# A new order for the counting stage, the first head and the tail of a graph layer with mixture-of-experts attention

## The chip, the cores and the metric

The kernel runs on one core of one Trainium2 chip. The metric is the device time of one execution in microseconds; several executions are made and the median counts. "us" below is microseconds.

## The reference

1250 tokens of width 1024 go through a graph layer (40,000 edges, sorted by destination, and a self loop for each node) and then through one transformer layer with 16 heads of width 64 whose value and output weights are chosen among 8 experts, and a feed-forward part of width 512. The core of it:

```
h = einsum('nd,od->no', layernorm(x), W) + b
deg = zeros(num_nodes).at[row].add(1.0)              # row, col: edges and self loops
norm = deg[row]**-0.5 * deg[col]**-0.5
x = x + segment_sum(norm[:, None] * h[col], row)

src = layernorm(x)
q, k = rope(einsum('bsd,hdp->bhsp', src, Wq)), rope(einsum('bsd,hdp->bhsp', src, Wk))
gv, go = gate(src, Wsel_v), gate(src, Wsel_o)        # sigmoid, the best 2 of 8 experts
v = einsum('bsd,bhse,hedp->bhsp', src, gv, Wv)
att = softmax(einsum('bhsp,bhtp->bhst', q, k) / sqrt(64))
o = einsum('bhst,bhtp->bhsp', att, v)
y = ln1(src + einsum('bhsp,bhse,hepd->bsd', o, go, Wo))
out = x + ln2(y + relu(y @ W1 + b1) @ W2 + b2)
```

## The kernel before

**Tiles and halves.** The tokens are 10 tiles (NT) of 125 (T). Every fp32 operand of a matmul is split into two fp16 numbers, a high half and a low half (what is left after the high one), and each product is three matmuls: high by high, high by low, low by high. As a rule ScalarE (ACT) makes the high half, and VectorE (DVE, activations) or GpSimd (POOL, weights) subtracts it for the low half. Each engine has one instruction stream of its own, written by hand in the order in which it is to run; semaphores tie the streams together. An instruction that must wait holds up all that stand behind it on its engine.

**Counting (0 to 265 us).** The kernel makes the dense matrix of edge counts, block by block: block b is the 125 destination nodes of tile b, in five windows of 25 (VB is 5). For 128 edges at a time (a chunk; one column of the edge table) DVE writes two one-hot tiles, of the source (`hot_src`, L978, 256 wide) and of the destination in its window (`hot_key`, L980, 128 wide), and PE multiplies one by the other into the window's sums (`count`, L1700). Ten pairs of buffers form a ring; `hot_ready` and `hot_used` are its semaphores. Of each window the first six chunks are a fixed part (FIXED is 30 one-hots), the rest come in rounds of ten, in a loop whose number of rounds the plan gives, a small table that was worked out from the sorted edges. So both engines read numbers of the plan into registers: `rounds_of` (L651) two for each block, and on DVE `firsts_of` (L656) five, the first chunk of each window, one instruction each:

```
def firsts_of(engine, b):
    return [engine.value_load(plan[0:1, VB * b + v:VB * b + v + 1], min_val=0, max_val=NCH - 1) for v in range(VB)]
```

At a block's end PE closes the sums (L1761), ACT takes them out, and SyncE sends them to DRAM (a_dram) and back with another layout. DVE then adds the self loop (`add_self`, L991), ACT makes the high half (L1395), DVE the low half (`a_low`, L996). `block_keys` (L985) makes the destination keys of the next block.

**Work set among the one-hots.** Between its one-hots DVE does the low half of the turned, normalised tile (`low_of_turned`, L972), the scale of the next tile, and in block 0 the low halves of the weight chunks. PE turns tile b+1 (`turn_tile`, L1691), multiplies tile b-1 by W in eight steps of six matmuls (`transform`, L1716, after two matmuls for the bias, L1710) and adds up the degrees of block b-2. ACT takes the raw products out (L1362) and the bank is then free for the next tile. The numbers of the one-hots behind which this work stands are written into the code:

```
parts = {2: 0, 7: 1, 11: 2, 15: 3, 19: 4, 23: 5}     # PE: one-hot number: transform step
TRANSFORM_LOW = (2, 8, 14, 20, 24)                   # DVE, block 0: low halves of weight chunks 3 to 7
```

The eight chunks of W (wg) come through two staging buffers: POOL issues the DMA (L802), ACT makes the high half (L1400), DVE the low half (L916), and only then the buffer takes the chunk after next.

**End of counting, aggregation and gates (to 424 us).** POOL splits the gate weights (`split`, three steps, L779, L783, L785) after `a_lo_ready >= NT`. The degrees give the scale factors, DVE makes the low halves of the scaled h (L1081), and PE aggregates tile by tile (L1786, L1798). Of each tile DVE adds the input, normalises it, makes the turned tile's low half (L972), and goes through the gates (sigmoid, `choose_best`, `choose_second`); PE computes the gates' logits from the turned tile (L1812).

**Heads.** Each of the 16 heads projects q and k (L1894), computes values of all experts (L1911) that DVE weighs by the gates, turns q and k (L1929), makes rough scores for the maxima (L1945) that PE turns (L1953) and ACT takes together with gates that came by DMA (L1560, L1609), then scores (L1964, L1965), exponentials, the weighted sum (L1980), its turning (L1989), and the output product (L1876). Meanwhile the weights of the next head are split: ACT the high half and a scaled copy, POOL the low half (L819, L826). The order on each engine comes from tables, `first_tensor_order`, `first_vector_order` and `first_scalar_order` for head 0, and `tensor_order`, `vector_order` and `scalar_order` for heads 1 to 15.

**Tail (from 2784 us).** `tail_order` is one list for all engines, of which each does its own part: the last head's output products ("output"), norm statistics on ACT (L1632, L1635, L1638), "scaled" on DVE (L1303 to L1305), "add" (L1313), "turn" on PE (L2025), the hidden product (L2038), its relu (L1657, L1659), the second product (L2060), then the last norm. The MLP weights are split on POOL, those of W1 in the last head, those of W2 from 2816 to 2839 us.

## Time and profile before

| what | value |
|---|---|
| median of the runs (lowest, highest) | 2938.77 us (2938.3, 2944.26) |
| the profiled execution's own time | 2939.79 us |
| its span | 2938.0 us |
| mean granted TensorE clock | 0.989 of full speed |
| PE busy | 2800.2 us (95%), 20209 matmuls |
| DVE busy | 1951.0 us (66%), 4509 |
| ACT busy | 1332.8 us (45%), 2609 |
| POOL busy | 404.0 us (14%), 286 |
| head 0 | 423.7 to 563.7 us, PE busy 128.9 of 140.0 |
| head 1 | 563.7 to 709.0 us, PE busy 143.7 of 145.3 |
| ACT, tail: statistics of a tile; high half; both relus | 2.5 us; 1.0; 1.3 |
| ACT, one pass over a 128x1024 weight chunk | 1.06 us |

"Busy" is the time in which an engine worked on instructions; what a queue does for itself (register loads, waits, issuing DMAs) is not in it. Idle time before an instruction is put down to what ended it: the work of another engine, a DMA, or "issue" where the profile shows nothing that it waited for. The shares of the page are means over all stages; the rows further down are taken stage by stage.

### The profile page before, as it was taken

The page shows a single profiled execution, that of the slowest core. Times are in us where ns is not written, and L with a number is a line of the kernel's source. Part 1 is how long each engine was busy: PE and PEld are TensorE (multiplying, and loading weights), DVE is VectorE, ACT ScalarE, POOL GpSimd, SP SyncE. Part 2 cuts the span into 40 slices and gives each one's busy share as a digit, 9 for nine tenths or more (in the row PEclk, how much of TensorE's full clock was granted, in tenths as well). Part 3 has the DMA queues.
Part 4 walks back from the last instruction along what each step waited for, and adds up shares of the span by engine and source line. Part 5 has one row for each costly group of instructions (what it writes and reads, how often), then busy time and mean ns, then how long its engine had stood idle before and what let it go on. Part 6 is the DMA issues. An engine that isn't in the chain of part 4 may idle for free.

```text
span 2938.0 us, 53714 instructions
## 1 busy us (share of the span) xinstructions
PE 2800.2 (95%) x20209; PEld 1610.7 (55%) x20209; DVE 1951.0 (66%) x4509; ACT 1332.8 (45%) x2609; POOL 404.0 (14%) x286
## 2 busy tenths in 40 slices
PE   4888988999999999999999999999999999999998
PEld 2444555555555555555555555555555555555544
DVE  7786786666666657575757575757575757575775
ACT  3343454535353535353535353535353536262554
POOL 1001012111110101010101010101020202020340
PEclk9998999999999999999999999999999999999999
DMA  4231226203030303030303030303030303030354
GB/s 134 83 83 51 85 96 117 77 20 82 20 82 20 82 20 82 20 81 20 82 18 83 16 86 15 86 15 86 15 86 15 86 15 86 15 86 15 93 103 115
DMA packets 94386, 181.66 MB, mean 62 GB/s; under 512 B 8450, under 2 KB 56118, under 8 KB 94012
## 3 DMA queue, kind: packets, MB, share of 16 engines
q1 hardware_dynamic: 46300, 121.19, 14.1%
q10 hardware_dynamic: 43664, 41.61, 6.0%
q0 software_dynamic: 4176, 15.49, 2.7%
q8 instruction: 165, 2.70, 0.4%
q14 instruction: 81, 0.66, 0.1%
HBM read 160.98 MB, written 22.40 MB: 62 GB/s over the span
## 4 chain that ended last, share of the span: by engine, by line
PE 83%; DVE 8%; ACT 3%; issue 3%; DVEq 2%; DMA 1%; ACTq 0%; POOL 0%; POOLq 0%
PE ps L1911 28%; PE ps L1876 27%; PE ps L1894 7%; PE ps L1980 4%; PE ps L1964 3%; PE ps L1965 3%; PE ps L1945 3%; PE ps L1786 2%; PE ps L2060 2%; DVE h_hi L978 2%; DVE h_lo L980 2%; PE ps L2038 1%; ACT pT L1553 1%; PE ps L1716 1%; DVE pT L1227 1%
## 5 line engine op out<-in xcount | busy, mean ns | idle before, releaser
L1876 PE MATMUL ps<-wo_hi,og_hi 128*128 128x512 f16 x1280 | 485.5, 379 | 2.0 <-DVE arena L1313 1.4
L1911 PE MATMUL ps<-wqkv_hi,xT_hi 128*128 128x512 f16 x1280 | 485.4, 379 | 0.0
L1911 PE MATMUL ps<-wqkv_lo,xT_hi 128*128 128x512 f16 x1280 | 485.3, 379 | 0.0
L1911 PE MATMUL ps<-wqkv_hi,xT_lo 128*128 128x512 f16 x1280 | 485.1, 379 | 0.0
L1876 PE MATMUL ps<-wo_hi,og_lo 128*128 128x512 f16 x1280 | 485.0, 379 | 0.0
L1876 PE MATMUL ps<-wo_lo,og_hi 128*128 128x512 f16 x1280 | 485.0, 379 | 0.0
L1551 ACT ACTIVATE p<-ps,consts 125x500 f32<-125x500 f32 x400 | 269.3, 673 | 278.4 <-PE ps L1965 167.3
L1227 DVE TENSOR_TENSOR pT<-p,pT 125x500 f16<-125x500 f32 x400 | 313.7, 801 | 95.3 <-ACT pT L1553 94.6
L826 POOL TENSOR_TENSOR wo_lo<-stage,wo_hi 128x1024 f16<-128x1024 f32 x64 | 136.2, 2128 | 1407.0 <-ACT stage L1586 1406.9
L1233 DVE SCALAR_TENSOR_TENSOR arena<-ps,arena 125x512 f32<-125x512 f32 x312 | 213.8, 686 | 147.3 <-PE ps L1876 147.2
L1553 ACT ACTIVATE pT<-ps,consts 125x500 f16<-125x500 f32 x400 | 269.7, 674 | 0.0
L819 POOL TENSOR_TENSOR wqkv_lo<-stage,wqkv_hi 128x640 f16<-128x640 f32 x120 | 173.7, 1448 | 564.6 <-ACT stage L1574 564.6
L1195 DVE TENSOR_TENSOR vprod<-ps,gv 125x512 f32<-125x512 f32 x160 | 110.3, 690 | 169.8 <-PE ps L1911 167.5
L1894 PE MATMUL ps<-wqkv_hi,xT_hi 128*128 128x128 f16 x1280 | 220.3, 219 | 0.0
L1894 PE MATMUL ps<-wqkv_hi,xT_lo 128*128 128x128 f16 x1280 | 220.1, 219 | 0.0
L1894 PE MATMUL ps<-wqkv_lo,xT_hi 128*128 128x128 f16 x1280 | 220.0, 219 | 0.0
L1220 DVE TENSOR_REDUCE mx<-ps 125x1 f32<-125x1000 f32 x160 | 190.8, 1192 | 27.8 <-PE ps L1945 27.8
L1911 PEld LDWEIGHTS ps<-wqkv_hi,xT_lo 128*128 128x128 f16 x1280 | 125.2, 98 | 151.3 <-issue 0.3
L1876 PEld LDWEIGHTS ps<-wo_hi,og_lo 128*128 128x128 f16 x1280 | 124.8, 98 | 151.9 <-issue 0.6
L1964 PE MATMUL ps<-qkT 128*128 128x250 f16 x800 | 193.3, 272 | 12.3 <-ACT qb L1560 6.4
L1539 ACT ACTIVATE qkT<-ps 128x250 f16<-128x250 f16 x160 | 58.6, 378 | 317.2 <-PE ps L1929 317.2
L1911 PEld LDWEIGHTS ps<-wqkv_hi,xT_hi 128*128 128x128 f16 x1280 | 125.2, 98 | 136.6 <-issue 0.3
(271 smaller groups left out, 5021.0 us busy)
## 6 DMA issues: line engine op xcount, KB each, us to landing
go_b<-goT_dram ACTq DMA_DIRECT2D x160, 250.0 KB, 4.7
stage<-wqkv SPq DMA_DIRECT2D x120, 320.0 KB, 3.0
stage<-wo SPq DMA_DIRECT2D x64, 512.0 KB, 3.9
xb<-x SPq DMA_DIRECT2D x20, 448.0 KB
a_dram<-h_hi SPq DMA_DIRECT2D x10, 560.0 KB
h_lo<-a_dram SPq DMA_DIRECT2D x10, 560.0 KB
x_dram<-xb SPq DMA_DIRECT2D x10, 500.0 KB
x_dram<-rowvecs POOLq DMA_DIRECT2D x10, 500.0 KB, 20.5
```

The costliest lines, as they stand in the source:

```text
L819: pool.tensor_tensor(wqkv_lo[:, c, :], stage[:, c % 2, 0:WQKV], wqkv_hi[:, c, :], ALU.subtract)\
L826: pool.tensor_tensor(wo_lo[:, c - KD, :], stage[:, c % 2, :], wo_hi[:, c - KD, :], ALU.subtract)\
L1220: chain.done(dve.tensor_reduce(mx[:, 0:1], ps[0:T, 0:2, 0:4 * T], mybir.AxisListType.XY, ALU.max))
L1227: dve.tensor_tensor(pT_lo[:, j % 2, 2 * u:2 * u + 2, :, 0:T], p_block(j, u), pT_hi[:, j % 2, 2 * u:2 * u + 2, :, 0:T], ALU.subtract).then_ ...
L1233: dve.scalar_tensor_tensor(into, ps[0:T, 6 + n % 2, :], 1.0 / (SQ * SW), into, ALU.mult, ALU.add)\
L1551: act.activation(p32[:, n % 2, :], scores, ACT.Exp, bias=consts[0:T, C_LNP:C_LNP + 1], scale=1.0 / (SQ * SQ * P ** 0.5))
L1553: act.activation(pT_hi[:, j % 2, 2 * u:2 * u + 2, :, 0:T], scores.rearrange("p (t s c) -> p t s c", t=2, s=CH), ACT.Exp, bias=consts[0:T, ...
L1876: last = pe.matmul(ps[:, 6 + half, :], o_part_[:, j % 2, k, a, :], w_part[:, k, half * HALF:(half + 1) * HALF], start=(k == 0 and o_part_ ...
L1894: last = pe.matmul(ps[:, 2 + i % 2, 0:2 * P], x_part[:, k, i, :], w_part[:, k, 0:2 * P], start=(k == 0 and x_part is xT_hi and w_part is w ...
L1911: last = pe.matmul(ps[:, values_bank(h, i), :], x_part[:, k, i, :], w_part[:, k, 2 * P:WQKV], start=(k == 0 and x_part is xT_hi and w_part ...
L1964: pe.matmul(into, qkT[:, 1, 2 * u + a, :], qkT[:, 0, CH * j:CH * (j + 1), 0:T], start=True, stop=False)
L1980: last = pe.matmul(ps[:, AV, base + first:base + 2 * P + 1], part[:, j % 2, t, a, :], vt[:, t, first:2 * P + 1], start=(t == 0 and part is ...
```

## The change

- **Loads.** `firsts_of` becomes one call that loads five registers at once and checks no bounds. On DVE the five numbers of the next block are loaded after one-hot 26 (before: after the loop), the two of `rounds_of` after one-hot 28 (before: after the keys).
- **DVE's places in a block.** The turned tile's low half from one-hot 4 to 9, `a_low` from 12 to 15, the scale from 16 to 22. Weight chunk 1's low half is made after the walk (the plan's last steps) instead of ahead of it, chunk 2's after the keys of block 0, and chunks 3 to 7 at 2, 12, 18, 24, 28.
- **PE's places.** Transform steps 0 to 6 at one-hots 4, 7, 11, 15, 19, 23, 27, only step 7 after the turned tile; the degrees at 29. The last transform has the degrees inside it.
- **ACT, start.** The first tile's high half ahead of that of weights chunk 4 (the fifth).
- **POOL.** The split of the gate weights waits for nine self-additions instead of ten low halves.
- **Gates stage.** On even tiles the turned tile's low half stands ahead of `choose_best` on DVE.
- **Head 0.** New order tables for PE, DVE and ACT.
- **Last head and tail.** ACT makes the high half and the scaled copy of the MLP weights (`high_mlp`): W1's chunks in the split slots 0 to 7 of the last head, W2's as "weights" in the tail's list; POOL only subtracts. In the tail's list the outputs stand further ahead.

Of the order tables the diff shows one line before and one after, of PE's in head 0.

```diff
 SUM_BANKS = (VB + 1) // 2
-TRANSFORM_LOW = (2, 8, 14, 20, 24)
+TRANSFORM_LOW = (2, 12, 18, 24, 28)
...
-                ("turn", 0, 7), ("values", 0, 4), ("turn", 0, 8), ("turn", 0, 9), ("rough", 0, 0), ("values", 0, 5),
+                ("turn", 0, 8), ("turn", 0, 9), ("rough", 0, 0), ("values", 0, 4), ("rough", 0, 1), ("values", 0, 5),
...
-            then("output", 0), then("statistics", 0), then("output", 1), then("statistics", 1), then("scaled", 0)
-            then("turn", 0), then("add", 0), then("output", 2)
+            then("output", 0), then("statistics", 0), then("output", 1), then("statistics", 1), then("add", 0)
+            then("output", 2), then("scaled", 0), then("add", 1), then("output", 3), then("turn", 0), then("add", 2)
             for t in range(1, 5):
                 then("statistics", t + 1), then("scaled", t), then("turn", t), then("halves", t - 1)
-                then("add", t), then("output", t + 2)
-            then("add", 5), then("output", 7), then("add", 6, 7)
+                then("output", t + 3), then("add", t + 2)
+            then("add", 7)
             for n in range(4):
-                then("hidden", n), then("statistics", n + 6), then("scaled", n + 5), then("turn", n + 5)
+                then("hidden", n), then("statistics", n + 6), then("weights", n), then("scaled", n + 5), then("turn", n + 5)
                 then("halves", n + 4), then("relu", n), then("hidden low", n)
...
         def firsts_of(engine, b):
-            return [engine.value_load(plan[0:1, VB * b + v:VB * b + v + 1], min_val=0, max_val=NCH - 1) for v in range(VB)]
+            _, values = nc.values_load_multi_w_load_instructions(
+                plan[0:1, VB * b:VB * (b + 1)], engines=[engine], min_val=0, max_val=NCH - 1,
+                skip_runtime_bounds_check_because="a first chunk is clamped to the chunks there are")
+            return values
         @block.sync
...
             pool.dma_start(sel_stage, wsel).then_inc(sel_in, 16)
-            pool.wait_ge(a_lo_ready, NT)
+            pool.wait_ge(a_self, NT - 1)
             pool.wait_ge(sel_in, 16)
...
                 pool.wait_ge(mlp_in[c % 2], 16 * (c // 2 + 1))
-                split(w1_hi[:, c, :], w1_lo[:, c, :], stage[:, c % 2, 0:F], mlp_split, SPLIT * c)
+                pool.wait_ge(mlp_split, SPLIT * c + 2)
+                pool.tensor_tensor(w1_lo[:, c, :], stage[:, c % 2, 0:F], w1_hi[:, c, :], ALU.subtract).then_inc(mlp_split, 1)
             pool.wait_ge(o_ready, PER_HEAD * H + LATE)
...
                 pool.wait_ge(mlp_in[c % 2], 16 * (c // 2 + 1))
-                split(w2_hi[:, c - KD, :], w2_lo[:, c - KD, :], stage[:, c % 2, :], mlp_split, SPLIT * c)
+                pool.wait_ge(mlp_split, SPLIT * c + 2)
+                pool.tensor_tensor(w2_lo[:, c - KD, :], stage[:, c % 2, :], w2_hi[:, c - KD, :], ALU.subtract)\
+                    .then_inc(mlp_split, 1)
             for t in range(NT):
...
                     .then_inc(wg_split, 1)
-            for k in range(2):
-                low_of_transform(k)
+            low_of_transform(0)
             dve.wait_ge(spans_spread, 1)
...
             dve.tensor_copy(walk[:, 6:7], walk_i[:, :]).then_inc(walk_ready, 1)
-            low_of_transform(2)
+            low_of_transform(1)
             dve.wait_ge(walk_turned, 1)
...
             block_keys(0)
+            low_of_transform(2)
             following = rounds_of(dve, 0)
-            firsts = firsts_of(dve, 0)
+            firsts = firsts_of(mybir.EngineType.DVE, 0)
             for b in range(NT):
...
                     one_hot(slot, firsts[v] + s, v, b % 2)
-                    if number == 4:
+                    if number == 9:
                         low_of_turned(b, 0, 6)
-                    if number == 12 and b >= 2:
+                    if number == 15 and b >= 2:
                         a_low(b - 2)
-                    if number == 16 and b + 1 < NT:
+                    if number == 22 and b + 1 < NT:
                         scale_of_tile(b + 1)
...
                         low_of_bias()
+                    if number == 26 and b + 1 < NT:
+                        upcoming = firsts_of(mybir.EngineType.DVE, b + 1)
+                    if number == 28 and b + 1 < NT:
+                        following = rounds_of(dve, b + 1)
                 if b + 1 < NT:
                     block_keys(b + 1)
-                    following = rounds_of(dve, b + 1)
                 with dve.Fori(0, rounds) as i:
...
                         one_hot(slot, column, v, b % 2)
-                if b + 1 < NT:
-                    firsts = firsts_of(dve, b + 1)
+                firsts = upcoming
                 if b >= 1:
...
                 sigmoid(t - 1)
-                if t == NT - 1:
+                early = t % 2 == 0 or t == NT - 1
+                if early:
                     low_of_turned(t, NT, 4)
                 choose_best(t - 1)
-                if t < NT - 1:
+                if not early:
                     low_of_turned(t, NT, 4)
...
             high_of_transform(3)
+            high_of_turned(0, 0, 6)
             high_of_transform(4)
             tile_statistics(1)
-            high_of_turned(0, 0, 6)
             for k in range(5, KD):
...
                         load_gates(j + 2)
+                def high_mlp(c):
+
+                    if c == 0:
+                        act.wait_ge(values_ready, NT * H)
+                    act.wait_ge(mlp_in[c % 2], 16 * (c // 2 + 1))
+                    act.wait_ge(mlp_split, SPLIT * c)
+                    hi = w1_hi[:, c, :] if c < KD else w2_hi[:, c - KD, :]
+                    staged = stage[:, c % 2, 0:F] if c < KD else stage[:, c % 2, :]
+                    act.activation(hi, staged, ACT.Copy, scale=SW).then_inc(mlp_split, 1)
+                    act.wait_ge(mlp_split, SPLIT * c + 1)
+                    act.activation(staged, staged, ACT.Copy, scale=SW).then_inc(mlp_split, 1)
+
                 for what, j, n in scalar_order() if h else first_scalar_order():
...
                         high_projections(n)
+                    if what == "split" and n < KD and h + 1 == H:
+                        high_mlp(n)
             act.wait_ge(b1_ready, 1)
...
                     statistics(norm_number(what, n), fin[n % 5])
+                if what == "weights":
+                    if n == 0:
+                        act.wait_ge(o_ready, PER_HEAD * H + LATE)
+                    high_mlp(KD + n)
                 if what == "halves":
...
                     last.then_inc(deg_ready, 1)
-            parts = {2: 0, 7: 1, 11: 2, 15: 3, 19: 4, 23: 5}
+            parts = {4: 0, 7: 1, 11: 2, 15: 3, 19: 4, 23: 5, 27: 6}
             pe.wait_ge(zeros_ready, 1)
...
                         transform(b - 1, range(parts[number], parts[number] + 1))
-                    if number == 25 and b >= 2:
+                    if number == 29 and b >= 2:
                         degrees(b - 2)
...
                 if b >= 1:
-                    transform(b - 1, range(6, KD))
-            transform(NT - 1)
+                    transform(b - 1, range(7, KD))
+            transform(NT - 1, range(0, 3))
             degrees(NT - 2)
+            transform(NT - 1, range(3, 7))
             degrees(NT - 1)
+            transform(NT - 1, range(7, KD))
             pe.wait_ge(many_found, 1)
...
```

How the streams look now, at three places. The first is DVE's stream from the end of the fixed part of block 1 to the end of its loop (h_hi is `hot_src`, h_lo `hot_key`; the plan is what TENSOR_LOAD reads). Before, at the end of the fixed part:

```order
L980 TENSOR_SCALAR h_lo<-h_hi,keys 125x128
L978 ISA
L978 TENSOR_SCALAR h_hi<-h_hi,edges 125x256
L980 ISA
L980 TENSOR_SCALAR h_lo<-h_hi,keys 125x128
L985 TENSOR_SCALAR keys<-edges 125x328
L651 TENSOR_LOAD plan
L651 ISA x2
L651 TENSOR_LOAD plan
L651 ISA x2
```

and at the loop's end:

```order
L980 TENSOR_SCALAR h_lo<-h_hi,keys 125x128
L1039 REGISTER_ALU
L1039 COMPARE_AND_BRANCH
L656 TENSOR_LOAD plan
L656 ISA x2
L656 TENSOR_LOAD plan
L656 ISA x2
L656 TENSOR_LOAD plan
L656 ISA x2
L656 TENSOR_LOAD plan
L656 ISA x2
L656 TENSOR_LOAD plan
L656 ISA x2
L991 TENSOR_TENSOR h_lo<-h_lo,consts 125x125
```

In the change, from one-hot 26 on:

```order
L985 TENSOR_SCALAR h_lo<-h_hi,keys 125x128
L656 TENSOR_LOAD plan
L983 ISA
L983 TENSOR_SCALAR h_hi<-h_hi,edges 125x256
L985 ISA
L985 TENSOR_SCALAR h_lo<-h_hi,keys 125x128
L983 ISA
L983 TENSOR_SCALAR h_hi<-h_hi,edges 125x256
L985 ISA
L985 TENSOR_SCALAR h_lo<-h_hi,keys 125x128
L651 TENSOR_LOAD plan
```

```order
L651 ISA x2
L651 TENSOR_LOAD plan
L651 ISA x2
L983 ISA
L983 TENSOR_SCALAR h_hi<-h_hi,edges 125x256
L985 ISA
L985 TENSOR_SCALAR h_lo<-h_hi,keys 125x128
L990 TENSOR_SCALAR keys<-edges 125x328
L1048 UNCONDITIONAL_BRANCH
L1048 ISA
```

and the loop's end:

```order
L985 TENSOR_SCALAR h_lo<-h_hi,keys 125x128
L1048 REGISTER_ALU
L1048 COMPARE_AND_BRANCH
L996 TENSOR_TENSOR h_lo<-h_lo,consts 125x125
```

Five loads with two register instructions behind each became one load without any, it moved from the loop's end to one-hot 26, and the two others moved from behind the keys (L985 before, L990 now) to one-hot 28.

The second is PE's stream at the end of a block (L1761, now L1788, closes the sums; L1691, now L1718, turns the next tile; L1716, now L1743, is the transform). Before:

```order
L1761 MATMUL ps<-h_hi,h_lo 128x1 x5
L1691 MATMUL ps<-consts,xb 128x125 x8
L1716 MATMUL ps<-arena,xT_hi 128x512 x4
L1716 MATMUL ps<-arena,xT_lo 128x512 x2
L1716 MATMUL ps<-arena,xT_hi 128x512 x4
L1716 MATMUL ps<-arena,xT_lo 128x512 x2
```

In the change:

```order
L1788 MATMUL ps<-h_hi,h_lo 128x1 x5
L1718 MATMUL ps<-consts,xb 128x125 x8
L1743 MATMUL ps<-arena,xT_hi 128x512 x4
L1743 MATMUL ps<-arena,xT_lo 128x512 x2
```

One transform step stands behind the turned tile where there were two; the other is now at one-hot 27.

The third is ACT's stream in the tail, one round of the second half of the list, in the change:

```order
L1655 ACTIVATE summed,mean<-arena 125x1024
L1658 ACTIVATE summed,square<-arena,mean 125x1024
L1661 ACTIVATE std<-square,consts 125x1
L1615 ACTIVATE wo_hi<-stage 128x1024
L1617 ACTIVATE stage<-stage 128x1024
L1363 ACTIVATE xT_hi<-ps 128x8x125
L1684 ACTIVATE h<-ps,b1c 128x500
L1686 ACTIVATE hT_hi<-ps,b1c 128x4x125
```

The rows with `wo_hi<-stage` and `stage<-stage` are the high half and the scaled copy of a chunk of W2, between the statistics of a tile and the high half of another; before, no row stood there, and POOL made both.

## Rows read from the trace of the kernel before

**Rows 1.** Waits of PE, 0 to 420 us: line, awaited line: us in total, times, longest.

```profile
PE ps L1700 <- DVE h_lo L980: 22.1, 20, 2.5
...
PE ps L1710 <- ACT xT_lo L1362: 8.7, 9, 1.3
```

**Rows 2.** Waits of DVE, 24 to 275 us: the same columns.

```profile
DVE h_hi L978 <- issue: 22.7, 11, 5.2
DVE h_lo L991 <- issue: 19.2, 8, 2.7
```

**Rows 3.** Timeline of DVE, one block: start, us, operation [idle before <-releaser].

```profile
142.90 0.29 DVE L991 TENSOR_TENSOR h_lo<-h_lo,consts 125x125 f32<-125x125 f32 x1 [2.12 <-issue]
...
158.68 0.29 DVE L978 TENSOR_SCALAR h_hi<-h_hi,edges 125x256 f16<-125x256 f16 x1 [1.68 <-issue]
...
165.03 0.29 DVE L991 TENSOR_TENSOR h_lo<-h_lo,consts 125x125 f32<-125x125 f32 x1 [2.67 <-issue]
```

**Rows 4.** Plan loads in DVE's queue, block 0: ns least/median/most, first and last start.

```profile
L651 DVEq TENSOR_LOAD <-plan x2: 299/301/303, 49.4 to 50.0; - x2
...
L656 DVEq TENSOR_LOAD <-plan x5: 298/304/310, 53.8 to 56.2; - x5
```

**Rows 5.** Timeline of PE: transform steps and four counts in the middle of a block.

```profile
149.48 1.03 PE L1716 MATMUL ps<-arena,xT_hi 128*128 128x512 f16 x4
...
150.78 0.60 PE L1700 MATMUL ps<-h_hi,h_lo 125*128 125x256 f16 x4
151.22 1.03 PE L1716 MATMUL ps<-arena,xT_hi 128*128 128x512 f16 x4
```

**Rows 6.** Timeline of all engines at the start of counting.

```profile
29.64 0.29 DVE L978 TENSOR_SCALAR h_hi<-h_hi,edges 125x256 f16<-125x256 f16 x1 [5.21 <-issue]
...
32.23 0.53 POOL L802 DMA_DIRECT2D arena<-wg  x1 [9.77 <-DVE arena L916]
...
35.96 1.06 ACT L1400 ACTIVATE arena<-arena 128x1024 f16<-128x1024 f32 x1 [5.07 <-DMA arena<-wg]
```

**Rows 7.** Timeline at the end of counting.

```profile
248.53 0.28 DVE L991 TENSOR_TENSOR h_lo<-h_lo,consts 125x125 f32<-125x125 f32 x1
...
259.38 0.29 DVE L991 TENSOR_TENSOR h_lo<-h_lo,consts 125x125 f32<-125x125 f32 x1 [3.86 <-DMA h_lo<-a_dram]
...
266.50 4.06 POOL L785 TENSOR_TENSOR wsel_lo<-arena,wsel_hi 128x2048 f16<-128x2048 f32 x1
...
267.35 3.76 DVE L1081 SCALAR_TENSOR_TENSOR h_lo<-xT_hi,dis,h_hi 125x512 f16<-125x512 f32 x1 [0.20 <-ACT h_hi L1449]
271.03 0.74 DVE L1081 SCALAR_TENSOR_TENSOR h_lo<-xT_lo,dis,h_hi 125x512 f16<-125x512 f32 x1
```

**Rows 8.** Timeline in the aggregation, tile 2.

```profile
320.06 1.20 DVE L972 SCALAR_TENSOR_TENSOR xT_lo<-ps,xT_hi 128x1000 f16<-128x1000 f32 x1
...
321.52 0.37 PE L1812 MATMUL ps<-wsel_hi,xT_hi 128*128 128x256 f16 x1 [2.82 <-DVE xT_lo L972]
```

**Rows 9.** Head 0: a wait of PE (423 to 566 us), then the timeline.

```profile
PE ps L1964 <- ACT qb L1560: 5.9, 1, 5.9
...
467.38 0.36 ACTq L1609 DMA_DIRECT2D goT_dram<-goT  x1
...
480.81 0.38 ACT L1560 ACTIVATE qb<-ps 65x250 f16<-65x250 f16 x1 [12.37 <-issue]
```

**Rows 10.** Timeline in the tail.

```profile
2792.17 1.91 PE L2025 MATMUL ps<-consts,arena 125*128 125x125 f32 x8 [4.11 <-DVE arena L1305]
...
2816.47 0.37 PE L2038 MATMUL ps<-xT_hi,wqkv_hi 128*128 128x500 f16 x1 [0.83 <-issue]
...
2831.32 3.07 DVE L1304 SCALAR_TENSOR_TENSOR arena<-arena,mean,gv 125x1024 f32<-125x1024 f32 x1
...
2843.97 0.37 PE L2038 MATMUL ps<-xT_hi,wqkv_hi 128*128 128x500 f16 x1 [0.24 <-ACT hT_hi L1659]
```

**Rows 11.** The page's second part: granted TensorE clock in 40 slices of 73.5 us.

```profile
PEclk9998999999999999999999999999999999999999
```

112 lines of the change are left out of this document (56 added, 56 removed).

## The prediction

> **What bounds the kernel now.** I read the waits of TensorE (PE) and VectorE (DVE) first, stage by stage. The program falls into counting (0 to 265 us: one-hot columns made by DVE, counted by PE), aggregation with the gates (to 424), sixteen heads of about 145 us, and the tail. In the heads PE is the bound and the change leaves the orders of heads 1 to 15 alone, so the room is in the other stages. In counting PE waits for one-hots 22.1 us and for ScalarE's copies of the raw sums 8.7 us [rows 1]. DVE is idle there too, and only because its own queue issues something else: 22.7 and 19.2 us are marked "issue" [rows 2]. The timeline shows where: DVE runs without a gap through a block, except after the keys and at the loop's end; the block lasts from 142.90 to 165.03, 22.13 us [rows 3]. In those gaps its queue loads plan numbers into registers, two (rounds) and five (first chunks) [rows 4]. So DVE sets the pace of counting, and a load in a gap costs its full length.
>
> **Counting, loads.** Loads start 0.60 us apart [rows 4]: two are 1.2 us, five are 3.0. The five show as 2.4 us of idle time (19.2 over 8 blocks [rows 2]), so the queue was about 0.6 to 0.7 us ahead of the engine. The two show whole, because the keys are waited for first. The change makes the five one load (the order shows one row and no register arithmetic) and moves all of them behind one-hots 26 and 28, where the queue is ahead. Removed per block: 1.2 + 2.4 = 3.6. Put back: 1.2 - 0.7 = 0.5 for the two, 0.1 for the one load of five numbers. That one's length is not in this trace: it lies between one load (0.3 busy, 0.6 apart) and five (3.0), and I take the nearer end, one load, since one instruction does it. 3.0 us per block, nine boundaries: **-27.0**.
> The covered part may also be larger: if the queue gets further ahead among plain one-hots than at the loop's end, the 0.5 goes too, 4.5 us more in all. The Trainium skill (Advanced Engine Details and Errata, Sequencer and Instruction Queues) gives VectorE a queue of eight and says that further instructions are queued while one runs; eight at half of a pair's 0.36 us would be 1.4 us ahead and the sum 2888 us. This trace shows about 0.7 [rows 2, 4].
>
> **Counting, does PE keep up?** A transform step of six matmuls takes 1.30 us (149.48 to 150.78), four counts 0.44 [rows 5]. A block asks PE for 8 steps (10.4), 40 counts (4.4), the bias (0.4), and about 1.6 for eight transposes, degrees and closing matmuls: 16.8 us, against 22.1 - 3.0 = 19.1 for DVE. Seven steps now lie among the 30 fixed one-hots and only one after the turned tile, so the raw sums leave PE's path earlier and its 8.7 us of waiting [rows 1] should go. DVE's long operations stand further apart (a low half at 9, 15, a scale at 22), under PE's steps. No extra time, no extra gain: DVE stays the bound.
>
> **Start.** The first one-hot starts at 29.64 after 5.21 us of loads [rows 6]. The second weights chunk's low half (about 1.2 us, and a wait for its high half) leaves the path ahead of the walk, and the third one covers loads. From the rows I work out a first one-hot at about 24.2: -5.4. But the chunks are a chain: a DMA lands 3.7 us after its issue (32.23 to 35.96), ScalarE's high half takes 1.06 [rows 6], the low half 1.2, and only then the buffer is free. Followed through the new places (2, 12, 18, 24, 28), high half 7 ends near 40.4 and the bias rows near 42.5, while DVE reaches one-hot 26, where it needs them, near 40.1: +2.4. Bounds: 0 and +4. Net **-3.0**. The swap of the first tile's high half with the fifth chunk's costs nothing: chunk 4 is needed at one-hot 12, over 2 us later.
>
> **End of counting.** The last block's sums come back by DMA at 259.38. After them POOL splits the gate weights, and while its subtraction runs (266.50, 4.06 us) DVE's first low half takes 3.76 us, where the next takes 0.74 [rows 7]. PE waits for it. The split now starts after self-addition 9 of ten, at 248.53 in this trace, and its three steps (4.06 and two shorter ones) are over by 257, inside DVE's idle 3.86 us and before anything urgent. Saved: 3.0. The degrees are now placed inside the last transform, so the chain to the scale factors starts when the last low half is ready, not after all 8 steps: 1.5. **-4.5**, between 0 and -6.
> At its new place the subtraction can hold the low half of block 8 instead: up to 3 us, of which a wait of 1 us would reach PE at the first degrees. The Trainium skill (SBUF — State Buffer, Who interferes with whom) says that a VectorE instruction with two inputs in SBUF contends with a GpSimd one that reads SBUF, and one of them blocks for the whole instruction; by it this 1 us is lost and the sum is 2893. The stretched 3.76 us here agrees with it [rows 7].
>
> **Aggregation.** On even tiles the low half waits behind the choice of the best expert: it starts at 320.06, and PE stands 2.82 us for it before the logits at 321.52 [rows 8]. Five operations of 0.46 us stand between; ahead of them it starts 2.3 us earlier. Tiles 2, 4 and 6 save about 2.7 (its slow restart too), 1.9 and 1.9; at tile 8 the next thing on the path is DVE's own addition for tile 9, up to 0.4 later, and nothing is saved. Odd tiles wait for ScalarE, so they keep their order. **-6.0**.
>
> **Head 0.** PE waits 5.9 us for the turned maxima, since ScalarE waits for a DMA (issued 467.38) and takes them at 480.81 [rows 9]. In the new order one value product moves from before the last two turns to after them, so the last turn and this DMA come about 5 us earlier. The same PE work lies before the wait in both. The DMA shares the engines with ten additions into x1, so it may not land 5 us earlier. Bounds 0 and -8 (with the two smaller waits). **-4.0**.
>
> **Last head and tail.** ScalarE takes the first two steps of each MLP weight split. In the last head these stand in slots that hold the same work in other heads: 0. In the tail PE idles 4.11 us before the first transposes; the fourth output now fills 2.6 of it, but must wait for an addition behind the scaling, so about 1.6 is won until the first hidden product. Then four rounds take from 2816.47 to 2843.97, 6.9 us each, with DVE stretched by POOL (3.07 us at 2831.32 for one pass over a tile) [rows 10]. I followed them with ScalarE's new 2 us per chunk: statistics 2.5, split 2.0, high half 1.0, relu 1.3, together 6.8 us per round, so one bound takes the place of the other. After hidden product 4 nothing is changed. Bounds +4 and -8. **-1.5**.
>
> **Sum.** -27.0 - 3.0 - 4.5 - 6.0 - 4.0 - 1.5 = -46.0, so the profiled execution (span 2938.0, time 2939.79, 0.03% above the median) goes to 2893.8 and the median of 2938.8 to 2892.8. I give 2893.
>
> **Rivals.**
> 1. *PE takes over in counting.* 16.8 of work, plus the waits that it shows now (8.7 / 9 and 22.1 / 9 = 3.4 us per block [rows 1]) is 20.2 us. If the two engines keep missing each other like that, a block saves 1.9 instead of 3.0: 10 us less, 2903. For it: both are close. Against: the steps are spread and the ring holds ten one-hots. 0.17.
> 2. *The loads stay uncovered.* Where DVE's queue stands at a slot's semaphore it is not ahead: 1.8 put back instead of 0.6, 11 us less, 2904. With the one load as long as five, 2.4 more per block: about 2925. 0.10 and 0.03.
> 3. *The loads are covered whole* (above): 2888 or a little under. 0.12.
> 4. *ScalarE is too slow in the last head and the tail*, or the new order of head 0 wins nothing: 8 us less, 2901. 0.06.
> 5. *Slower: PE's clock falls.* In the counting slices (the first four) the granted clock is 0.9, 0.9, 0.9 and 0.8 of 2.4 GHz [rows 11]. PE's waits there shift; were it granted 1.2 GHz for the stage, its 16.8 us become 33, above DVE's 22.1, and nine blocks cost 100 us more, 3020 in all. It decides once the stage's mean clock is under 16.8 / 22.1 = 0.76. Against: the change takes waits away. 0.02.
>
> **Numbers.** Forecast 0.48 (its own range 2886 to 2899), the rivals as given, 0.02 for no effect at all. A measurement can tell 0.2% (5.9 us) from no change. Faster by more than that: all but rival 5, part of rival 2's long load and the last 0.02: 0.95. Same 0.02, slower 0.03. The range takes in rivals 1 to 4 except the long load: 2880 to 2908.
>
> **What would show it.** A block (from one self-addition to the next) of about 19.1 us; DVE's "issue" idle down from 41.9 to about 10; one load row of five numbers per block, short; no wait of PE for the raw sums; a wait at the bias rows in block 0; DVE's first low half after the degrees at 0.74; PE's wait for the even low halves gone; the maxima of head 0 taken about 4 us earlier against the head's start; hidden product 4 about 2 us earlier against the end of head 15. Wrong would be: a block above 20 us, PE waiting for nothing while DVE waits for slots (rival 1), or loads that still show as gaps (rival 2).

## The result and the profile after

The changed kernel takes 2910.1 us in the median (2908.98 to 2912.74, four runs) against 2941.5 for the kernel before on the same footing, a ratio of 0.9895 with a 95% interval of 0.9878 to 0.9912: 31 us faster, between 26 and 36. The forecast was 46, and the measured time lies outside its range of 2880 to 2908. The profiled execution has a span of 2908.6 us, 29.4 less than before.

The gain by stages, from the two timelines (the start of the first one-hot, of self-additions 0 and 8, of the first aggregation matmul, and of the first q-k projection of heads 0, 1 and 15):

| stretch | before | after | difference | forecast |
|---|---|---|---|---|
| up to the first one-hot | 29.64 | 25.53 | -4.1 | -5.4 |
| first one-hot to self-addition 0 (blocks 0 and 1) | 47.96 | 47.14 | -0.8 | -3.6 |
| self-addition 0 to 8 (blocks 2 to 9) | 170.93 | 161.66 | -9.3 | -21.0 |
| to the first aggregation matmul | 23.30 | 20.67 | -2.6 | -4.5 |
| aggregation and gates | 151.79 | 145.50 | -6.3 | -6.0 |
| head 0 | 139.86 | 135.17 | -4.7 | -4.0 |
| heads 1 to 14 | 2069.80 | 2069.31 | -0.5 | 0 |
| last head and tail | 304.72 | 303.62 | -1.1 | -1.5 |

Nearly all that is missing is missing in the counting blocks. Of the waits of VectorE (DVE) between 24 and 275 us, those that answer to [rows 2] and what stands beside them now (us in total, times, longest):

```profile
DVE h_hi L983 <- issue: 14.9, 18, 1.4
...
DVE h_hi L983 <- PE ps L1727: 4.2, 6, 1.0
DVE h_hi L983 <- DVE keys L990: 4.0, 9, 0.5
DVE h_lo L1013 <- ACT h_lo L1432: 2.9, 1, 2.9
...
DVE h_lo L985 <- issue: 0.7, 3, 0.3
```

"Issue" fell from 41.9 to 15.6 us where about 10 was forecast, and DVE now waits for slots of TensorE (PE): 4.2 us against 0.5. The 2.9 us are the stall at the bias rows (`low_of_bias`, L1013). PE's own waits, 0 to 420 us, beside [rows 1]:

```profile
PE ps L1727 <- DVE h_lo L985: 20.2, 17, 4.3
...
PE ps L1737 <- ACT xT_lo L1371: 7.0, 9, 1.3
...
PE ps L1752 <- DVE aT_lo L1001: 1.7, 1, 1.7
```

The wait for the raw sums (L1737, was L1710) is still there, 7.0 of 8.7 us. One block of DVE in the timeline, to be laid beside [rows 3]:

```profile
113.62 0.28 DVE L996 TENSOR_TENSOR h_lo<-h_lo,consts 125x125 f32<-125x125 f32 x1
...
127.11 0.28 DVE L983 TENSOR_SCALAR h_hi<-h_hi,edges 125x256 f16<-125x256 f16 x1 [0.72 <-issue]
...
128.89 0.29 DVE L983 TENSOR_SCALAR h_hi<-h_hi,edges 125x256 f16<-125x256 f16 x1 [0.97 <-issue]
...
130.02 0.28 DVE L983 TENSOR_SCALAR h_hi<-h_hi,edges 125x256 f16<-125x256 f16 x1 [0.44 <-DVE keys L990]
...
133.61 0.28 DVE L996 TENSOR_TENSOR h_lo<-h_lo,consts 125x125 f32<-125x125 f32 x1
```

It lasts 19.99 us, not 19.1: the load of five numbers leaves a gap of 0.72 us behind one-hot 26, the two others one of 0.97 behind one-hot 28, 1.69 where 0.6 was forecast. The load itself, by line (ns least/median/most), beside [rows 4]:

```profile
L656 DVEq TENSOR_LOAD <-plan x10: 599/1188/1192, 24.8 to 207.7; - x10
```

Five numbers in one instruction take 1.19 us, four times what one number takes. Three of the ten take 0.60, and they are the same three in every kernel that has this load behind one-hot 26: those of blocks 0, 4 and 8, whose numbers begin at places 0, 20 and 40 of the plan, the only multiples of four among the ten. Why that halves the time no run shows. Four of the eight blocks of the stretch take 20.0 us like this one. Three others with loads take 20.96, 21.54 and 20.45; the last has no loads and takes 18.75. The end of counting, beside [rows 7]:

```profile
238.67 4.07 POOL L788 TENSOR_TENSOR wsel_lo<-arena,wsel_hi 128x2048 f16<-128x2048 f32 x1
238.94 5.11 DVE L1001 TENSOR_TENSOR aT_lo<-h_lo,aT_hi 125x1250 f16<-125x1250 f32 x1 [4.33 <-ACT aT_hi L1404]
...
253.53 0.75 DVE L1089 SCALAR_TENSOR_TENSOR h_lo<-xT_hi,dis,h_hi 125x512 f16<-125x512 f32 x1 [1.13 <-ACT h_hi L1458]
```

The 3.76 us low half is 0.75 now; the low half of block 8, 1.46 us by itself, took 5.11 beside POOL's subtraction, and PE waited 1.7 us for it.

Head 0, timeline, beside [rows 9]:

```profile
442.08 0.36 ACTq L1630 DMA_DIRECT2D goT_dram<-goT  x1
...
455.35 0.38 ACT L1569 ACTIVATE qb<-ps 65x250 f16<-65x250 f16 x1 [12.22 <-issue]
```

From the head's start (423.62 and 400.50) the DMA is issued 2.2 us earlier, the maxima are taken 2.3 us earlier, and PE waits 2.6 us for them instead of 5.9.

### The profile page after: what moved, and what is told of

The parts are those of the page before. It is cut to its first block, busy times and chain, and to the rows that moved or that the text cites. A ratio compares the mean times of both kernels' runs of the same rounds, so it can differ in the third digit from the quotient of the medians.

```text
span 2908.6 us, 53598 instructions
## 1 busy us (share of the span) xinstructions
PE 2785.6 (96%) x20209; PEld 1607.8 (55%) x20209; DVE 1939.5 (67%) x4509; ACT 1348.7 (46%) x2633; POOL 378.5 (13%) x262
## 4 chain that ended last, share of the span: by engine, by line
PE 84%; DVE 7%; ACT 4%; issue 3%; DMA 1%; DVEq 1%; POOL 0%; ACTq 0%; POOLq 0%
PE ps L1905 28%; PE ps L1940 28%; PE ps L1923 7%; PE ps L2009 4%; PE ps L1993 3%; PE ps L1994 3%; PE ps L1974 3%; PE ps L2089 2%; PE ps L1743 1%; PE ps L1815 1%; PE ps L2067 1%; DVE h_lo L985 1%; DVE h_hi L983 1%; ACT pT L1562 1%; PE ps L1718 1%
## 5 line engine op out<-in xcount | busy, mean ns | idle before, releaser
L1940 PEld LDWEIGHTS ps<-wqkv_lo,xT_hi 128*128 128x128 f16 x1280 | 125.2, 98 | 136.1
```

The source lines that it names most:

```text
L1940: last = pe.matmul(ps[:, values_bank(h, i), :], x_part[:, k, i, :], w_part[:, k, 2 * P:WQKV], start=(k == 0 and x_part is xT_hi and w_part ...
```

## Experiments

Times of single executions are given by stretch, since the stages are separate in the trace; a whole kernel is compared only where it was timed in rounds.

**1. The loads alone.** The kernel before with the new `firsts_of` and the new places of the two loads on DVE, nothing else.

> The kernel before with DVE's loads alone changed: one load of five numbers after one-hot 26, the two others after one-hot 28. In the changed kernel the one load lasts 1.19 us, 0.72 of it uncovered, and the two show 0.97. Theory A (price: the load is long and hardly covered): the same 0.72 and 0.97 stand here, a block goes from 22.1 and 21.6 us to about 20.2, eight blocks and a bit, -12 to -15 us in all against the kernel before. Theory B (PE sets the new pace, so what the spread of PE's work does matters most): without the spread PE's waits for the raw sums stay, blocks stay at 21 or more, -5 us or less.

2937.0 us, ratio 0.9985 (0.9976 to 0.9995): 4 us less in all, of which the stretch from self-addition 0 to 8 has no part. It took 172.28 us, 1.4 more than before; the first one-hot came 3.0 us earlier. The loads' gaps are about as in the changed kernel, but other waits took their place (DVE, 73 to 246 us):

```profile
DVE h_hi L981 <- issue: 12.7, 15, 1.4
DVE xT_lo L975 <- ACT xT_hi L1359: 9.5, 8, 1.4
```

DVE reaches the turned tile's low half at one-hot 4 sooner and stands there until ScalarE (ACT) has made the high half. Theory A falls for this kernel. Theory B's number holds, though the wait that took over is not the one that it named.

**2. The old load, in the new place.**

```
-            _, values = nc.values_load_multi_w_load_instructions(...)
+            return [engine.value_load(...) for v in range(VB)]      # still behind one-hot 26
```

> The changed kernel, but the five numbers come by five single loads at one-hot 26. Starts 0.60 us apart, so 3.0 us of the queue against 1.19. Theory A: the gap after one-hot 26 grows by 1.8, from 0.72 to about 2.5, and a block from 20.0 to 21.8; add_self 0 to add_self 8 takes 161.7 + 13 = 174 us. Theory B (PE is the bound): much of it disappears in PE's slack, under +7 us in that stretch.

The gap after one-hot 26 is 2.6 to 2.9 us, about as theory A has it. The stretch takes 179.25 us, 5 more than it has, and 17.6 more than with the one load: DVE's load gaps are 26.6 us in it against 11.7, its waits for slots 5.8 against 3.8.

**3. The loads behind long operations.**

```
                     if number == 9:
                         low_of_turned(b, 0, 6)
+                        if b + 1 < NT:
+                            upcoming = firsts_of(mybir.EngineType.DVE, b + 1)
...
+                    if number == 15 and b + 1 < NT:
+                        following = rounds_of(dve, b + 1)
...
-                    if number == 26 and b + 1 < NT:
-                        upcoming = firsts_of(mybir.EngineType.DVE, b + 1)
-                    if number == 28 and b + 1 < NT:
-                        following = rounds_of(dve, b + 1)
```

> The changed kernel, but the load of five numbers stands right behind the turned tile's low half (1.19 us, one-hot 9), and the two others right behind the low half of the sums (1.45 us, one-hot 15). Theory A (a load is covered by the operation that runs while the queue works, so by a long one wholly and by one-hots of 0.28 hardly): both gaps go, 1.7 us per block, -12 to -15 us against the changed kernel, a block of 18.3. Theory B (PE is already the bound at 20.0 us per block): the gaps go, but DVE waits for slots instead, a block stays above 19.5, under -4 us.

2899.6 us, ratio 0.9864 (0.9847 to 0.9880), 10.5 us below the changed kernel. The stretch takes 150.46 us, blocks 18.5 to 19.9. The two loads behind the 1.45 us operation leave no gap; the load of five numbers behind the 1.19 us one leaves between 0.18 and 1.42 (this is the largest), and is itself stretched there, to between 1.9 and 2.6 us:

```profile
110.53 1.19 DVE L977 SCALAR_TENSOR_TENSOR xT_lo<-ps,xT_hi 128x1000 f16<-128x1000 f32 x1
...
113.14 0.29 DVE L983 TENSOR_SCALAR h_hi<-h_hi,edges 125x256 f16<-125x256 f16 x1 [1.42 <-issue]
```

PE is not the bound at 20 us: theory A holds in kind, a little under its 12 to 15 us, and theory B's 4 is passed. Of the 11.2 us of the stretch, 6.5 are load gaps (5.2 instead of 11.7) and 3.6 are waits for slots that went with them (0.2 instead of 3.8).

**4. One number instead of five.** At one-hot 26 a single `value_load` serves all windows. The kernel leaves out the four other numbers, so it counts other chunks, with the same operations.

> The changed kernel, but at one-hot 26 one number is loaded and used for all five windows (the counts are those of other chunks; the operations are the same). Theory A (the load's price goes by its numbers): the load lasts 0.3 us where five took 1.19, the gap of 0.72 goes, a block is 19.3, add_self 0 to add_self 8 some 5.5 us shorter than 161.7. Rival (a load costs 0.6 us whatever it holds, what shows is its fixed part): the gap stays near 0.5 or more. Theory B: the gap goes and slot waits take its place.

The gap after one-hot 26 is gone. The stretch takes 151.86 us, 9.8 shorter, more than the 5.5 expected. The gap of the two other loads shrank too, from 0.97 or more to 0.23 to 0.41, and TensorE's clock stood at 1.2 GHz for 3.4 us instead of 13.7. This kernel also computes fewer register values between its one-hots, so the rest is not the load's alone.

**5. Two loads of five numbers.** The load is issued twice behind one-hot 26.

> The changed kernel with the load of five numbers issued twice at one-hot 26, the same registers' worth each time. The first shows 0.72 of its 1.19 us. Theory A (the queue is ahead by what the two show to be missing, 0.47 us, and every further load costs its whole length): the gap after one-hot 26 is 1.9 us, the stretch of self-addition 0 to 8 8 us longer, about 169. Rival (what shows is a fixed price of a restart, not the load): a gap below 1.2, 164 or less.

The trace holds ten loads, not twenty: the unused one had been dropped, so this is the changed kernel once more (stretch 159.58 us). Then both used:

> As the run with the load issued twice, where the compiler had dropped the first one (ten loads in the trace, not twenty): now both are used, two numbers of the first and three of the second, so both are issued. Theory A (0.47 us are covered, every further load costs its whole length): the gap after one-hot 26 is 0.72 + 1.19 = 1.9 us, a block of 19.99 goes to 21.2. Rival (what shows is a fixed price of a restart): a gap below 1.2, a block under 20.5.

Timeline of a block:

```profile
131.82 0.29 DVE L983 TENSOR_SCALAR h_hi<-h_hi,edges 125x256 f16<-125x256 f16 x1 [1.95 <-issue]
```

The gap is 1.95 us, close to 0.72 + 1.19 = 1.91. So 0.47 us of the long load is covered among one-hots and a second one costs its whole length. The stretch takes 175.69 us, 14.0 more than in the changed kernel: 7.2 more of load gaps (18.9 against 11.7) and 5.9 more of waits for slots (9.7 against 3.8).

**6. The places, in four corners.** With TensorE's places of before (steps 2 to 23, degrees 25, two steps behind the turned tile), all else as changed:

> The changed kernel with TensorE's places as before: transform steps at one-hots 2 to 23, the degrees at 25, two steps behind the turned tile. With the loads alone the stretch from self-addition 0 to 8 took 172.3 us, with everything 161.7. Theory A (the wait of DVE for ACT's high half at one-hot 4, 9.5 us there, is cured by the low half's move to one-hot 9 alone): the stretch is 163 us or less. Theory B (it is cured only because TensorE turns the tile and frees the bank earlier, one step instead of two behind it): DVE waits for that high half again or for slots, and the stretch is 167 us or more.

With VectorE's places of before (4, 12, 16):

> The changed kernel with VectorE's places as before (turned low half at one-hot 4, sums' low half at 12, scale at 16), TensorE's new places kept. The fourth corner: stretch from self-addition 0 to 8 172.3 us with both old, 188.1 with TensorE's old and VectorE's new, 161.7 with both new. Theory A (TensorE's places alone carry it: with one step instead of two behind the turned tile its work is spread, its clock stays up): 165 or less, few slices at half clock. Theory B (VectorE's low half at one-hot 4 waits for ACT's high half whatever TensorE does): a wait of about 1.2 us per block for it, 170 or more.

With all new places and the loads as before:

> The changed kernel with the loads as before (five single ones behind the loop, two behind the keys), everything else kept. Stretch from self-addition 0 to 8: 170.9 us before, 161.7 changed, 172.3 with the loads alone. Theory A (loads and places need each other: VectorE's gaps come back whole, about 4.0 us per block where the changed kernel shows 2.1): 161.7 + 7 x 1.9 = 175 us, at most 5 less with TensorE's clock up. Theory B (the places, by TensorE's clock, are what gained, the loads little): 165 or less.

| loads | PE's places | DVE's places | stretch, us | granted clock | DVE waits |
|---|---|---|---|---|---|
| old | old | old | 170.93 | 0.94 | loads 28.2 |
| new | old | old | 172.28 | 0.94 | loads 12.7, ACT's high half 9.5 |
| old | new | new | 170.68 | 0.94 | loads 28.8 |
| new | old | new | 188.14 | 0.86 | loads 11.9, slots 29.1 |
| new | new | old | 163.49 | 0.96 | loads 9.3, ACT's high half 8.3 |
| new | new | new | 161.66 | 0.96 | loads 11.7, slots 3.8 |
| behind long ones | new | new | 150.46 | 1.00 | loads 5.2, slots 0.2 |

In this stretch new loads alone win nothing and new places alone win nothing; together they win 9.3 us. Each row is one execution. Four more of kernels with the counting code of row six gave 158.9 to 160.1 us, so that row may stand up to 2.8 lower. PE's places carry the most: 8.8 us with DVE's old ones (rows two and five), 26 with its new ones (rows four and six). DVE's new places win 1.8 to 4.6 us with PE's new ones and lose 16 with PE's old ones. The clock is in the windows view (stretch; its length, busy us of PE, PE's weight loads, DVE, ACT and POOL with counts; granted clock; DMA share; GB/s). Changed kernel, kernel with PE's old places, kernel with the loads behind long operations, each from its self-addition 0 to 8:

```profile
72.67:234.33 161.66, 146.98 (x981) 85.16 (x980) 142.57 (x686) 62.95 (x98) 0.00 (x0) 0.96 0.30 84
```

```profile
70.94:259.08 188.14, 168.35 (x985) 90.58 (x984) 143.62 (x686) 63.38 (x98) 0.00 (x0) 0.86 0.26 72
```

```profile
69.29:219.75 150.46, 137.50 (x981) 81.49 (x981) 141.54 (x687) 62.53 (x98) 0.00 (x0) 1.00 0.32 90
```

The same 981 or so matmuls keep PE busy for 137.5, 147.0 and 168.4 us. In slices of 1 us the granted clock is at one of its two levels, 2.4 or 1.2 GHz; with PE's old places it is at 1.2 for about seven microseconds at the turn of every block. There (PE, then DVE; timeline):

```profile
97.06 1.91 PE L1743 MATMUL ps<-arena,xT_hi 128*128 128x512 f16 x4
...
99.62 1.25 PE L1743 MATMUL ps<-arena,xT_hi 128*128 128x512 f16 x4
...
101.14 0.49 PE L1727 MATMUL ps<-h_hi,h_lo 125*128 125x256 f16 x3
...
103.00 1.03 PE L1743 MATMUL ps<-arena,xT_hi 128*128 128x512 f16 x4
```

```profile
101.56 0.29 DVE L983 TENSOR_SCALAR h_hi<-h_hi,edges 125x256 f16<-125x256 f16 x1 [1.73 <-PE ps L1727]
...
104.72 0.29 DVE L983 TENSOR_SCALAR h_hi<-h_hi,edges 125x256 f16<-125x256 f16 x1 [1.98 <-PE ps L1727]
```

The two transform steps behind the turned tile take 4.1 us (97.06 to 101.14) instead of 2.6, most of it at half clock, and DVE's ring of ten is full. Before the next fall, at 117 us, PE had waited 1.30 us for a one-hot of the loop. In the changed kernel the clock is at 1.2 GHz at four block ends, about 3.4 us each, and the blocks that begin there are the long ones (DVE waits 0.96, 0.96 and 0.68 us for slots); in the kernel with covered loads it never is.

**7. Three edits undone at once, in three stages.**

> The changed kernel with three edits undone that lie in three stages: the gate weights' split waits for ten low halves again, on even tiles the choice of the best stands ahead of the low half, and head 0 has its old tables. If each edit does its own stage's gain: self-addition 8 to the first aggregation matmul 20.7 goes to about 22 (the 3.76 us low half is back, the 5.11 us one goes), aggregation to head 0 145.5 goes to 151.8, head 0 135.2 to 139.9. Rival: the stages gained because they began earlier or in another phase, and one of them keeps its time.

23.33 us to the aggregation, 149.99 to head 0, 140.06 for head 0. The first and the last are the values of before. In the aggregation 4.5 of the 6.3 us come back. But an undone edit is not all that differs here, for the same code takes different times in different kernels, with the time for which PE's clock is at 1.2 GHz in the stage:

| stage, code | us at 1.2 GHz | us |
|---|---|---|
| aggregation, new order (five kernels, the changed one among them) | 13.7 | 145.4 to 145.7 |
| the same (four) | 16.4 to 17.1 | 146.7 to 147.5 |
| the same (five) | 22.6 or 22.7 | 148.9 to 149.0 |
| aggregation, old order (this one; loads alone; before) | 16.8; 17.3; 21.8 | 150.0; 150.4; 151.8 |
| head 0, new tables (five, the changed one among them) | 0 | 135.0 to 135.9 |
| the same (three) | 6.8 to 7.1 | 137.8 to 138.3 |
| head 0, old tables (this one; loads alone; before) | 6.8 to 7.1 | 139.9 to 140.1 |

At like times of half clock the new order of the aggregation is worth about 3 us and the new tables of head 0 about 2. The rest of the 6.3 and the 4.7 us goes with the clock.

**8. The tail's two halves.** POOL's splits with the new order:

> The changed kernel with POOL making all three steps of the MLP weights' splits again, the tail's new order kept. The start of head 15 to the end of the span takes 303.6 us now and 304.7 before. Theory A (ScalarE's added 2 us a chunk take back what the outputs' order won, as forecast): 302 or less. Theory B (POOL's splits stretched DVE and were the bound, the order wins little): 304 or more.

305.0 us from the start of head 15. ScalarE's splits with the old order:

> The changed kernel with the tail's old order, ScalarE still making the high halves and scaled copies of the MLP weights. From the start of head 15 to the end of the span: 304.7 us before (old order, POOL splits), 303.6 now, 305.0 with the new order and POOL splits. If ScalarE's splits are the gain and the order adds nothing, as the last number says: 303.6 again or less. If the two need each other (ScalarE's added work is paid for by the outputs that stand further ahead): 305 or more.

305.0 us again, against 304.7 before and 303.6 in the changed kernel. This does not settle what the two edits are worth: in five other kernels with the changed kernel's code for it this stretch took 305.4 us, with two falls to 1.2 GHz about 160 and 170 us behind the start of head 15, and in eight others 303.6 or 303.7. A difference of 1.1 or 1.4 between single executions is less than that.

**9. The gate weights' split, two of its steps a block earlier.**

```
-            pool.wait_ge(a_self, NT - 1)
+            pool.wait_ge(a_self, NT - 2)             # high half and scaled copy
...
+            pool.wait_ge(a_self, NT - 1)             # subtraction
```

> The changed kernel, but POOL makes the first two steps of the gate weights' split a block earlier, so that the subtraction alone follows self-addition 8 and lies in 234.5 to 238.6 us of that trace, ahead of the low half of block 8 at 238.94 that took 5.11 us beside it. Theory A (the subtraction is what stretched it): that low half takes 1.46 us, TensorE's wait of 1.7 us for it goes, self-addition 8 to the first aggregation matmul goes from 20.7 to about 19. Rival (the chain through the last block's sums by DMA sets the end there): the low half is short, the stretch still takes 20.5 or more.

The low half takes 1.47 us and the stretch 19.47: theory A. But block 9 took 20.50 us where other kernels with this counting code had 17.3 to 18.8, and its timeline says why:

```profile
212.01 1.93 POOL L812 TENSOR_SCALAR wsel_hi<-arena 128x2048 f16<-128x2048 f32 x1 [164.71 <-DVE h_lo L1001]
212.02 1.97 DVE L990 TENSOR_SCALAR h_lo<-h_hi,keys 125x128 f16<-125x128 f16 x1
214.03 1.94 POOL L814 TENSOR_SCALAR arena<-arena 128x2048 f32<-128x2048 f32 x1
214.10 1.92 DVE L990 TENSOR_SCALAR h_lo<-h_hi,keys 125x128 f16<-125x128 f16 x1
216.12 0.24 DVE L990 TENSOR_SCALAR h_lo<-h_hi,keys 125x128 f16<-125x128 f16 x1
```

Both one-hots of 0.24 us that began beside a POOL operation ended 0.05 us after it.

**10. Versions for speed.** Loads swapped between the long operations, and the next keys ahead of the scale:

> A version for speed: the changed kernel with the two round numbers loaded behind the turned tile's low half, the five numbers behind the low half of the sums, and the next block's keys ahead of the scale at one-hot 22, so that one wait serves both. Theory A (the queue's loads are covered by long operations, DVE is the bound down to its work): the gaps of 5.2 us and the 3.1 us behind the keys in the loads-behind-long run go mostly, the stretch from self-addition 0 to 8 is 144 to 147 us against 150.5, the kernel 4 to 6 us below that run's 2899.6. Theory B (TensorE is the bound now: its 17.3 us of 19 busy): waits for slots take their place, under 2 us.

2898.3 us, ratio 0.9856 (0.9839 to 0.9872). The gap behind the keys is gone, the two loads behind the 1.19 us operation leave 0.36 to 1.36 instead; the stretch is the same, 150.35. Then more edits, with the early split and without:

> A version for speed: loads behind the two long operations as in the loads-behind-long run, the next keys ahead of the scale, the bias row's halves on ScalarE ahead of the last weights chunk's high half (VectorE waited 2.92 us for them), and the gate weights' split begun a block earlier. From that run's 2899.6: keys -3, bias -2.5, split -1.5, so 2892 to 2894 if VectorE's own work is the bound. If TensorE is (its clock falls again, or slot waits grow): 2896 to 2900.

> The last version for speed (2897.9) with the gate weights' split back behind self-addition 8. There its first two steps held one one-hot each for 1.97 and 1.92 us where one takes 0.24, and block 9 took 20.3 us against 17.5: block 9 back to about 17.7, the low half of block 8 long again (5.1 us, 1.2 at the end): 1.5 us less, 2896. If it is TensorE's clock that decides between these versions, anything from 2893 to 2900.

2897.9 us (0.9851, 0.9834 to 0.9867) and 2898.4 (0.9855, 0.9839 to 0.9872). The stall at the bias rows is gone (first one-hot to self-addition 0 takes 41.76 us in the second, 45.77 in experiment 3). Without the early split block 9 takes 18.0 instead of 20.3, and the total does not follow. These versions cannot be told apart, nor surely from experiment 3; all four are 10 to 12 us below the changed kernel and 40 to 44 below the one before.

## Why the prediction was wrong, by its steps

**Counting, loads: the term that failed.** "Removed per block 3.6" was right: the gaps of 2.1 to 2.7 and 1.68 us are gone but for the 0.44 behind the keys. "Put back 0.5 + 0.1" was 0.97 + 0.72. The load of five was priced as a load of one (the nearer end of a range that reached to 3.0); it takes 1.19 us. And the queue is 0.47 us ahead of the long load, not 0.7, and covers less than 0.3 of the two short ones (the 1.68 us held the 0.44 behind the keys too, so 1.24 became 0.97). By these numbers about 0.6 us of a block's 1.1 is the load's length and 0.5 the cover. That is 1.1 us for each of the seven blocks between self-additions 0 and 8 that have loads, 7.6 of the 11.7 us missing there. The rival "loads stay uncovered" had the size (1.8 put back, measured 1.69), but not its reason: it had the queue stand at a slot's semaphore, and the gaps are the same in the blocks of 19.99 us, where DVE waits for no slot. With the loads behind long operations (experiment 3) the stretch took 150.5 us, where the forecast comes to 149.9. The Trainium skill (Runtime: NRT & Kernel Launch, Instruction fetch mechanics) gives about 200 ns per register even for a bulk load, told of loads from HBM at launch. By it five would take 1.0 us, an estimate; seven loads here took 1.19, 238 ns for each number, and three took 0.60, so its figure would have come nearer than the price of one load. Its queue of eight (Advanced Engine Details and Errata, Sequencer and Instruction Queues) was a ground for the larger cover of rival 3, and the measured 0.47 us speaks against using it so.

**Counting, does PE keep up: half right.** PE's work was put at 16.8 us a block; at 2.4 GHz it is 137.5 / 8 = 17.2. That DVE stays the bound held in the blocks of 19.99 us. The step that moving PE's places gives "no extra time, no extra gain" failed: without them the loads' gain is lost whole (experiment 6). The "raw sums leave PE's path" was wrong, 7.0 of 8.7 us of waiting stayed. What the step left out is the clock: rival 5 asked for a fall over the whole stage, while it falls for 3.4 or 6.8 us at a time, already before the change (21.5 us of the stretch then, 13.7 now). In the changed kernel the three long blocks with loads are 3.0 us over 19.99, mostly waits for slots; that and the 7.6 us leave 1.1 of the 11.7, half of it in block 9 (18.75 against 18.19). Four more kernels with the same counting code gave 158.9 to 160.1, with the same load gaps (11.7) and 6.8 to 10.2 us at 1.2 GHz, so 2 to 3 us of this stretch differ from kernel to kernel though its code does not.

**Start.** The chain through chunk 7 and the bias rows came as followed: a stall of 2.92 us against 2.4. The first one-hot started at 25.53 instead of the forecast 24.2; in other kernels with this start it lay between 23.5 and 25.6, so the difference means little.

**End of counting.** The 3.0 us of the first low half came; of the warned 1 us at the first degrees it was 1.7. 2.6 instead of 4.5, within the step's bounds. Experiment 3 has the same code and took 22.31 us there, not 20.67, with 3.4 us of it at 1.2 GHz, so part of the 2.6 may be the clock's. The Trainium skill (SBUF — State Buffer, Who interferes with whom) says that whoever comes second to the shared ports is blocked for the whole instruction. The low half with two inputs agrees (5.11 us). So do the one-hots with one input each in experiment 9: the page counts tensor_scalar among the operations that can enter a mode with both ports.

**Aggregation, head 0, tail.** -6.3, -4.7 and -1.1 against -6.0, -4.0 and -1.5. The sizes are near, in the first two partly by luck. In the aggregation about 3 us are the order's and 3 go with the clock: before, it was at 1.2 GHz for 21.8 us of the stage, now for 13.7. In head 0 the maxima came 2.3 us earlier, not 4; the tables are worth about 2 us, and the rest goes with a clock that did not fall there, as it had before for 6.8 us (experiment 7). The forecast had no term for the clock in either. Whether the new orders themselves keep it up is not shown; with the same orders it fell in other kernels.

In the tail the first hidden product came 2.3 us earlier (1.6 forecast) and the fifth 2.8. The four rounds between them take 27.0 us, before 27.5: 6.75 each, as forecast (6.8). The first three come 5.96 us apart, and then PE has caught up with ScalarE. The profile names POOL here, but no chunk of W2 is waited for at this place; the program waits for DVE's low half, and that for ScalarE's high half:

```profile
2811.40 1.20 DVE L977 SCALAR_TENSOR_TENSOR xT_lo<-ps,xT_hi 128x1000 f16<-128x1000 f32 x1 [2.24 <-ACT xT_hi L1363]
...
2812.86 0.37 PE L2067 MATMUL ps<-xT_hi,wqkv_hi 128*128 128x500 f16 x1 [2.57 <-POOL wo_lo L879]
```

Behind this wait 1.7 us are lost. From the fifth to the sixth hidden product PE is busy for the whole 12.81 us, before 11.13 with the same 56 matmuls, and the clock is at 1.2 GHz for 3.4 us of it, before for none. So the bound was followed rightly, and the 1.1 us are what the clock left of 2.8.

## What to carry to other kernels

A register load is not free because it is one instruction: five numbers took 1.19 us here, in most places, where one took 0.30. It is covered only by what its engine already has in hand, so put it behind a long operation, not among short ones (10.5 us here, the shorter waits for slots included). Two engines that are both near the bound must be costed together: in the counting stretch the loads alone won nothing and the places alone won nothing. And look at the granted clock in slices of a microsecond, not as a mean: 0.96 over a stage was four falls to half clock, each at a block's end. And compare a stage with the same code in several kernels before calling its gain an edit's: half of the aggregation's gain and more than half of head 0's went with the clock.

## What was not expected of the hardware

- A one-hot of 0.24 us, fp16 with one tensor input, took 1.97 us beside a POOL operation of 1.93 that began 0.01 us before it.
- The load of five numbers took 0.60 us where they begin at a multiple of four in the plan and 1.19 elsewhere. Issued behind the 1.19 us low half of the turned tile it took 1.9 to 2.6 us (experiment 3), behind the 1.45 us low half of the sums 0.60 and 1.19 as ever (first kernel of experiment 10); why was not settled.
- The same counting code took 158.9 to 161.7 us in five kernels, with PE's clock at 1.2 GHz for 7 to 14 us of it, and the same tail 303.6 or 305.4 us.
